# A projection in order of time, one operation per tap, and PSUM banks handed from x to z

### What is the reference?

```python
mod = (_silu(L0_c) @ L0_wmod).reshape(4, 6, 1, -1)          # sa, ca, ga, sb, cb, gb
h = _layernorm(x) * (1 + ca) + sa
xn = _layernorm(h, ln_gamma, ln_beta)
xz = jnp.einsum('bld,ed->ble', xn, W_in)                    # 128 -> 2 * 256
x_part, z = jnp.split(xz, 2, axis=-1)
x_conv = silu(causal_depthwise_conv(x_part, conv_w, conv_b))  # 4 taps along time
state = state @ A.T + x_part_t @ Bm.T                       # scan over 1024 steps, 16 states
out_t = (x_conv_t + state @ Cm) * sigmoid(z_t)
x = x + ga * (h + out @ W_out.T)
h = _layernorm(x) * (1 + cb) + sb
x = x + gb * moe(h)                                         # 16 experts, 128 rows per expert
```

### What was edited?

- The products for x write PSUM in order of time (chunk, then step), each from half of the chunks and all eight steps. A channel half of a batch is one two-bank tile of PSUM, `pair`.
- `u`, `conv` follow in order of time, so a tap is one operation over 1,024 - s columns.
- Channel half 1 of batches 0 to 2 is not copied to `u`: VectorE's taps read it from PSUM, and the next batch's first x product waits for `conv_done`. Half 0, and all of the last batch, are copied by ScalarE; those two banks then receive the z products of the same batch.
- The z products write pairs of steps interleaved, and the seed, the state products and the output projection read or write with matching strides.
- The state products of a batch come after its second z product, in the last batch before its first x product; filler for batches 1 and 2 and after the last batch is gone, and the order of ScalarE's work and of VectorE's work during the scan is changed.

```diff
...
-        bank = [ctx.enter_context(nc.psum_tensor(f"bank{i}", [P, W], F32)) for i in range(8)]
+        low = [ctx.enter_context(nc.psum_tensor(f"bank{i}", [P, W], F32)) for i in range(2)]
+        pair = [ctx.enter_context(nc.psum_tensor(f"pair{i}", [P, 2 * W], F32)) for i in range(2)]
+        high = [ctx.enter_context(nc.psum_tensor(f"bank{i}", [P, W], F32)) for i in range(6, 8)]
+        bank = low + [pair[i][:, h * W:(h + 1) * W] for i in range(2) for h in range(2)] + high
...
-        u = over_u[:, 0:M * STEPS * CH].rearrange("p (m j c) -> p m j c", m=M, j=STEPS)
+        u = over_u[:, 0:M * STEPS * CH].rearrange("p (m t) -> p m t", m=M)
...
+        def x_pair(b, m):
+            return pair[(b + m) % 2]
+
+        def z_tile(b, k):
+            if b == B - 1 and k >= M:
+                return y_bank
+            return pair[b % 2][:, (k % 2) * W:(k % 2 + 1) * W]
+
+        def x_copied(b, m):
+            return b == B - 1 or m == 0
...
-                    act.activation(sc_bank[q][:, :].rearrange("p (m t) -> p m t", m=M),
-                                   conv[:, :, b, q * QC:(q + 1) * QC], ACT.Silu).then_inc(silu_done, 1)
+                    steps = conv[:, :, b, :].rearrange("p m (c j) -> p m c j", j=STEPS)[:, :, :, 2 * q:2 * q + 2]
+                    act.activation(sc_bank[q][:, :].rearrange("p (m c k) -> p m c k", m=M, k=2), steps, ACT.Silu
+                                   ).then_inc(silu_done, 1)
...
-                    for hf in range(2):
-
-                        n += 1
-                        act.wait_ge(xz_mm, n)
-                        if b > 0:
-                            act.wait_ge(conv_done, 2 * (b - 1) + m + 1)
-                        src = xz_bank[(n - 1) % 4]
-                        tiles = src[:, :].rearrange("p (j c) -> p j c", c=CH)
-                        act.activation(u[:, m, hf * HALF:(hf + 1) * HALF, :], tiles, ACT.Copy)
-                        act.activation(conv[:, m, b, hf * W:(hf + 1) * W], src[:, :], ACT.Identity,
-                                       scale=conv_w[:, CONV_TAPS * (m + 1) - 1:CONV_TAPS * (m + 1)],
-                                       bias=conv_b[:, m:m + 1]).then_inc(xz_read, 1)
-                        if b in (1, 2) and m + hf == 1:
-                            power_step(b, m)
-                    if b + 2 < B and m == 0:
-                        first_norm(b + 2, m)
...
+            def first_tap(b, m):
+
+                if b > 0 and m == 0:
+                    act.wait_ge(conv_done, 2 * (b - 1) + 1)
+                for h in range(2):
+                    act.wait_ge(xz_mm, 8 * b + 2 * m + h + 1)
+                    src, half = x_pair(b, m)[:, h * W:(h + 1) * W], slice(h * W, (h + 1) * W)
+                    if x_copied(b, m):
+                        act.activation(u[:, m, half], src, ACT.Copy)
+                    act.activation(conv[:, m, b, half], src, ACT.Identity,
+                                   scale=conv_w[:, CONV_TAPS * (m + 1) - 1:CONV_TAPS * (m + 1)],
+                                   bias=conv_b[:, m:m + 1]).then_inc(xz_read, 1)
+
+            def gate(b, k):
+
+                hf, m = k // M, k % M
+                act.wait_ge(xz_mm, 8 * b + 4 + k + 1)
+                act.activation(gate_z[:, m, b, hf * W:(hf + 1) * W], z_tile(b, k)[:, :], ACT.Tanh, scale=0.5
+                               ).then_inc(xz_read, 1)
+
+            for b in range(B - 1):
+                if b == 1:
+                    first_norm(b + 2, 0)
+                first_tap(b, 0)
+                if b == 0:
+                    first_norm(b + 2, 0)
+                else:
+                    power_step(b, 0)
+                first_tap(b, 1)
+                if b > 0:
+                    power_step(b, 1)
+                gate(b, 0)
+                if b > 0:
+                    power_step(b, 2)
+                act.wait_ge(tr_done, 2 * (b + 1))
+                second_norm_half(b + 1, 0)
+                gate(b, 1)
+                second_norm_half(b + 1, 1)
+                transposed(b + 1, 0)
+                transposed(b + 1, 1)
+                gate(b, 2)
+                if b == B - 2:
+                    act.wait_ge(pow_mm, 12)
+                    act.activation(last_pad[:, :, PAD:], small_bank[:, 0:2 * (P + S)].rearrange(
+                        "p (r t) -> p r t", r=2), ACT.Copy).then_inc(pow_ready, 1)
+                gate(b, 3)
+
+            b = B - 1
+            first_tap(b, 0)
+            first_tap(b, 1)
+            gate(b, 0)
+            gate(b, 1)
+            act.wait_ge(xz_read, 8 * b + 4)
             seed(0)
+            gate(b, 2)
+            act.wait_ge(xz_read, 8 * b + 6)
             seed(1)
+            gate(b, 3)
...
             pe.wait_ge(in_win, 16)
-            for b in range(B):
-                for hf in range(2):
-                    if b > 0:
-                        pe.wait_ge(xnt_ready, 2 * (b - 1) + hf + 1)
-                    if b == 0 and hf == 1:
-                        keep_busy(y_bank, P, P, P)
-                    elif 0 < b < B - 1:
-                        keep_busy(tr_bank[hf], *((W, P, P) if hf == 0 else (P, P, P)))
-                    pe.wait_ge(xn_ready, 2 * b + hf + 1)
-                    for k in range(HALF):
-                        ins = pe.transpose(tr_bank[hf][:, k * P:(k + 1) * P], xn[:, hf * HALF + k, :],
-                                           ident[:, :])
-                    ins.then_inc(tr_done, 1)
-                n = 8 * b
-
...
+            def x_part(b, m, h):
+
+                if h == 0:
+                    if b == 0:
                         pe.wait_ge(raw_ready, B)
-                    return xz_bank[n % 4]
-
-                def x_part(m, hf):
-                    pe.wait_ge(xnt_ready, 2 * b + hf + 1)
-                    pe.matmul(take_bank(n)[:, :], win_t[:, m * P:(m + 1) * P],
-                              xn_t[:, b % 2, hf * HALF:(hf + 1) * HALF, :], start=True, stop=True
-                              ).then_inc(xz_mm, 1)
-
-                x_part(0, 0)
-                n += 1
-                x_part(0, 1)
-                n += 1
-                if b in (1, 2):
-                    power_product(b, 0)
-
+                    elif m == 0:
+                        pe.wait_ge(conv_done, 2 * b)
+                    else:
+                        pe.wait_ge(xz_read, 8 * b)
+                pe.wait_ge(xnt_ready, 2 * b + 2)
+                chunks = slice(h * (CH // 2), (h + 1) * (CH // 2))
+                by_step = x_pair(b, m)[:, :].rearrange("p (c j) -> p j c", j=STEPS)
+                pe.matmul(by_step[:, :, chunks], win_t[:, m * P:(m + 1) * P], xn_t[:, b % 2, :, chunks],
+                          start=True, stop=True).then_inc(xz_mm, 1)
+
+            def z_part(b, k):
+
+                hf, m = k // M, k % M
+                if k >= 2:
+                    pe.wait_ge(xz_read, 8 * b + (k + 3 if b < B - 1 else 7 * (k - 2)))
+                elif x_copied(b, 0):
+                    pe.wait_ge(xz_read, 8 * b + 2)
+                else:
+                    pe.wait_ge(conv_done, 2 * b + 1)
+                by_pair = z_tile(b, k)[:, :].rearrange("p (q c i) -> p q i c", q=2, i=2)
+                steps = xn_t[:, b % 2, hf * HALF:(hf + 1) * HALF, :].rearrange("p (q i) c -> p q i c", q=2)
+                pe.matmul(by_pair, win_t[:, INNER + m * P:INNER + (m + 1) * P], steps, start=True, stop=True
+                          ).then_inc(xz_mm, 1)
+
+            def into_state(b):
+
+                pe.wait_ge(xnt_ready, 2 * b + 2)
                 if b == 0:
                     pe.wait_ge(pow_ready, 6)
                     pe.wait_ge(const_ready, 5)
                                     xn_t[:, b % 2, i, :], start=(i == 0), stop=(i == STEPS - 1))
                 ins.then_inc(scan_in, 1)
-                for hf in range(2):
-                    x_part(1, hf)
-                    n += 1
-                    if b in (1, 2) and hf == 0:
-                        power_product(b, 1)
-                    if b == B - 1:
-                        scan_product(hf)
-                for k in range(2 * M):
-                    hf, m = k // M, k % M
-                    pe.matmul(take_bank(n)[:, :], win_t[:, INNER + m * P:INNER + (m + 1) * P],
-                              xn_t[:, b % 2, hf * HALF:(hf + 1) * HALF, :], start=True, stop=True
-                              ).then_inc(xz_mm, 1)
-                    n += 1
-                    if b in (1, 2) and k == 0:
-                        power_product(b, 2)
-                    if b == 2 and k == 2:
-                        pe.wait_ge(pow_ready, 12)
-                        pe.wait_ge(const_ready, 7)
-                        for r in (1, 2):
-                            ins = pe.matmul(small_bank[:, (r - 1) * (P + S):r * (P + S)], select_last[:, :],
-                                            powers[:, r, :], start=True, stop=True)
-                        ins.then_inc(pow_mm, 1)
-                    if b == B - 1:
```

(178 more changed lines are left out.)

### What did one profiled run look like?

One profiled execution on the slowest core, in us unless ns is written; L12 is line 12 of the kernel. 1 busy time (PEld: TensorE's weight loads), 2 busy tenths in 40 slices (PEclk: granted clock), 3 DMA queues, 4 the chain that ended last, 5 costly groups with the idle time before them and its releaser, 6 DMA issues.

```text
span 186.5 us, 4074 instructions
## 1 busy us (share of the span) xinstructions
PE 166.1 (89%) x1404; PEld 118.3 (63%) x1404; DVE 144.0 (77%) x446; ACT 111.1 (60%) x263; POOL 95.4 (51%) x113
## 2 busy tenths in 40 slices
PE   0597899999999999998889999997787999899993
PEld 0364464664665675597767884343436898799992
DVE  3599999999999699979999996798697734142092
ACT  3197989999989953560689977440432553544200
POOL 5476849509414000393999995000578875672400
PEclk9999999999999999999999999999999999999999
DMA  5978850000000000003763334780111122114857
GB/s 135 340 232 249 264 160 0 0 0 0 0 2 0 4 0 0 4 4 111 211 246 112 118 112 164 246 259 6 29 47 42 56 46 42 18 18 150 284 198 276
DMA packets 15076, 19.51 MB, mean 105 GB/s; under 512 B 2512, under 2 KB 9936, under 8 KB 15056
## 3 DMA queue, kind: packets, MB, share of 16 engines
q1 hardware_dynamic: 13968, 17.94, 29.3%
q0 software_dynamic: 1088, 1.31, 3.5%
HBM read 12.69 MB, written 6.55 MB: 103 GB/s over the span
## 4 chain that ended last, share of the span: by engine, by line
PE 47%; DVE 15%; issue 12%; ACT 10%; POOL 9%; DMA 5%; SPq 1%; POOLq 0%; DVEq 0%
PE bank L1100 9%; POOL gate_z L501 6%; PE bank L882 6%; PE bank L1119 5%; PE bank L998 4%; PE bank L910 4%; DVE st L1177 3%; ACT xn L544 3%; PE bank L897 3%; PE bank L1084 3%; DMA y<-in_w_mod 2%; PE bank L984 2%; ACT xhat L544 2%; POOL rstd L410 2%; PE bank L970 2%
## 5 line engine op out<-in xcount | busy, mean ns | idle before, releaser
L410 POOL TENSOR_TENSOR rstd<-var,minus_half 128x4 f32<-128x4 f32 (+1 forms) x20 | 23.7, 1185 | 26.7 <-DVE var L1185 21.6
L1203 DVE SCALAR_TENSOR_TENSOR conv<-over_u,vec,conv 128x127 f32<-128x127 f32 (+5 forms) x48 | 35.1, 777 | 0.5
L501 POOL DMA_INDIRECT gate_z<-norm_rows,slot_row x16 | 16.7, 1043 | 20.8 <-DVE slot_row L1407 16.2
L767 PE MATMUL bank<-win_t,ident 128*128 128x128 f32 (+1 forms) x86 | 25.1, 424 | 0.0
L767 PEld LDWEIGHTS bank<-win_t,ident 128*128 128x128 f32 x86 | 12.9, 191 | 8.3 <-issue 7.9
L544 ACT ACTIVATE xhat<-hs,neg_shift,rstd 128x128 f32<-128x128 f32 x28 | 11.5, 482 | 10.6 <-POOL neg_shift L412 9.4
L882 PE MATMUL bank<-xn_t,win_t 128*128 128x512 f32 x32 | 16.3, 616 | 1.0 <-ACT xn_t L569 1.0
L998 PE MATMUL bank<-over_w,y 128*128 128x128 f32 x128 | 16.3, 281 | 0.8 <-DVE y L1329 0.8
L998 PEld LDWEIGHTS bank<-over_w,y 128*128 128x128 f32 x128 | 15.0, 191 | 2.4 <-DVE y L1329 1.4
L1100 PE MATMUL bank<-gate_z,conv 128*128 128x128 bf16 x288 | 16.4, 219 | 0.0
L1100 PEld LDWEIGHTS bank<-gate_z,conv 128*128 128x128 bf16 x288 | 16.2, 98 | 0.2 <-issue 0.2
(11 more groups left out here) (231 smaller groups left out, 381.5 us busy)
## 6 DMA issues: line engine op xcount, KB each, us to landing
experts<-in_w SPq DMA_DIRECT2D x24, 128.0 KB, 3.1
norm_rows<-xhat SPq DMA_DIRECT2D x8, 256.0 KB, 2.1
sum_rows<-hs SPq DMA_DIRECT2D x8, 256.0 KB, 2.3
hs<-sum_rows SPq DMA_DIRECT2D x8, 256.0 KB, 6.8
out<-hs SPq DMA_DIRECT2D x7, 256.0 KB, 2.6
xs<-in_x SPq DMA_DIRECT2D x3, 512.0 KB, 6.9
over_u<-in_w SPq DMA_DIRECT2D x9, 128.0 KB, 2.6
over_c<-in_w SPq DMA_DIRECT2D x6, 128.0 KB, 2.7
```

What stands on the lines that cost most here:

```text
L410: ins = pool.tensor_tensor(r, var[:, kind, b, j0:j0 + n], minus_half[:, 0:n], ALU.pow)
L501: pool.indirect_dma_start(out=picked[:, t // B, t % B, :], out_offset=None, in_=norm_rows, in_offset=bass.IndirectOffsetOnAxis(ap=slot_row ...
L767: pe.matmul(dest[:, 0:n], ident[:, :], win_t[:, 0:n], start=True, stop=True)
L1203: ins = dve.scalar_tensor_tensor(out=out, in0=seen, scalar=tap, in1=out, op0=ALU.mult, op1=ALU.add)
```

### How long did it take before?

| | us |
|---|---|
| median of the runs before | 189.27 |
| the profiled execution | 188.33 |
| its span | 186.5 |
| PE busy | 166.1 (89%) |
| DVE busy | 144.0 (77%) |
| ACT busy | 111.1 (60%) |
| POOL busy | 95.4 (51%) |

### What was predicted before the run?

The prediction took VectorE's period between 36 and 61 us as the bound, falling from 13.8 to about 12.0 us. Its terms, 2.5 + 2.0 - 0.9 + 0.7 = 4.3 us saved, gave 185.0 us, range 182.0 to 189.0.

### Faster or slower?

The kernel now needs 1.6% more time.

The changed kernel takes 192.07 us (median of four runs, 191.58 to 193.56) against 189.42 us before (188.82 to 189.69). The ratio is 1.0158 with a 95% interval of [1.0094, 1.0221]: it is slower, by about 2.7 us. The interval lies wholly above 1, but it leaves open whether the loss reaches 2%. A few executions of the kernel before were in a slower state (192.07 to 192.79 us); they are left out of the ratios but not of the medians, so a ratio need not equal the quotient of two medians.

The account below looks back on a forecast made before the run.

Parts of the forecast that it names:

- VectorE's period is the bound: Batches between 36 and 61 us: VectorE's period sets the pace and falls from 13.8 to about 12.0 us.
- The new wait of the x products for VectorE's last tap of the previous batch: Start of each next batch's x products: this wait makes VectorE's period, about 12.0 us, a hard bound.
- The size of the tap: VectorE's taps: one operation of 1.13 us replaces a pair spanning 1.39 us, so six take about 6.8 us.
- the 2.5 us that the last batch's transposed tiles were to gain: Last batch, before the scan: its transposed tiles should be ready near 59 us instead of 61.5.
- The state products first: Last batch: state products ahead of its four x products, where two stood before them, start the scan 2 us earlier.
- The extra projection product: Scan's path: about one projection product more, costing 0.94 us.
- The single tap on the path: Tap on the path at 83.01 us: one operation instead of two taking 2.44 us, saving about 0.7 us.
- The strides: Gated stage's eight projects: stride-two weight loads might add 0.7 us each, 5.6 us, giving 190.6 us; slower overall had chance 0.13.

### Why was the prediction wrong?

**The main cause.** The prediction gave 185.0 us and the kernel took 192.07. In batches 1 and 2 TensorE does three small products that double the powers of A. The change put the third of them behind the second z product and the eight state products (those that make the scan's input), while ScalarE still copies its result ahead of the next batch's norms. That closes a ring: the norms on ScalarE lead over the transposes to TensorE's x products, z products, state products and this power product, and from there back to ScalarE's copy and the next norms. ScalarE waits 2.30 us for the product in each of the two batches, and the last batch's norms start at 60.00 us instead of 57.19. With that product moved back to its place after the first z product, and everything else of the change kept, the kernel took 189.37 us: 2.70 us less, all of the measured loss (0.9991 of the kernel before, interval 0.9959 to 1.0022). Below, "with the power product early" means this kernel. The kernel before with only that product moved two z products later went from 189.74 to 191.55 us.

**The step that failed first** was that VectorE's period is the bound: its load was put at 12.0 us a batch, TensorE's products at 11.3 us, and so nothing of TensorE's could matter. The sum for VectorE was 0.9 us too low (its own work is about 12.9 us a batch), but that isn't the main failure: these sums speak of loads and not of order. The ring through the power product took 13.75 us with every engine on it partly idle. The diff shows the move, and the prediction didn't follow what stands behind that product on ScalarE.

**The new wait of the x products for VectorE's last tap of the previous batch**, called a hard bound, bound nothing in batch 2 of the changed kernel: the taps ended at 49.39 us and the x products started at 51.63. With ScalarE copying both channel halves of every batch, so that this wait is gone, the norms still came 14.73 and 13.74 us apart (14.71 and 13.75 in the changed kernel), and the kernel took 193.85 us. Only with the power product early did it come forward, for 0.33 us.

**The size of the tap.** An operation over about 1,020 columns was estimated at 1.13 us; it takes 1.28, and starts every 1.28 to 1.30 us. The saving was put at 1.8 us a batch; it is 8.75 - 7.75 = 1.0, and 0.8 in the next batch (8.52 - 7.75). Most of that looks like what an operation costs whatever its length: with every tap cut in two again, into pieces of about 512 columns, six taps took 0.9 us more.

**Where the gain went, once the ring is open.** With the power product early, VectorE has the last batch's variance at 54.5 us, 0.9 us earlier than before. But the longer tap that starts just then holds GpSimd: the power took 1.97 us instead of 1.03, and the second of its two small operations 0.43 instead of 0.20. The norms start at 57.17 against 57.19 before. So of the 2.5 us that the last batch's transposed tiles were to gain, nothing is left here. With every tap also cut into two pieces of about 0.7 us the power took 1.43 us, but VectorE's taps were 0.9 us a batch longer and the kernel took 190.84 us (one run).

**The state products first**, that is the last batch's state products ahead of its x products, were to give another 2 us. With the power product early, the norms start at the same time as before and the scan's input is copied at 64.68 instead of 65.36: 0.7 us. Of the missing 1.3 us, 0.6 were never there to gain: the state products need both halves of the transposed tiles, and in the kernel before the two x products ahead of them started at 61.55, when only the first half was there (the second came at 62.17). Another 0.4 went as z products and a tanh are now interleaved with the transposes of the two halves, so that the second half comes at 62.54, and 0.3 as the state products take 2.05 us of the chain instead of 1.78.

**The further terms.** The extra projection product was to cost 0.9 us during the scan. It didn't: from the copy of the input to the finished state it is 13.6 us both before (65.36 to 78.95) and with the power product early (64.68 to 78.30). The cost came one step later. The single tap on the path took 1.51 us instead of 2.44, 0.9 us better where 0.7 was forecast, but the second unit's gating now waits 0.85 us more, for the last z product, which stands on TensorE between the products of the first two units with the finished state. From the finished state to the first sum it is 6.4 us both times.

**The strides**, named as the way to slower, are real and small. The sixteen output-projection products of a unit, with weights at every second column, take 2.08 us instead of 1.98; with neighbouring columns put back they take 1.98. That is 0.8 us over eight units if all stood on the path. With the power product early, the first sum of the gated stage is 0.7 us ahead of the kernel before, and the first maximum of the routing only 0.3 us; the 0.4 us between are about what the stride costs. From the first unit's transposes to the last unit's norm the changed kernel takes 20.5 us, and 20.1 with neighbouring columns put back. The 0.7 us per unit feared was seven times too much.

**Not settled:** with the power product early, the routing starts 0.3 us ahead of the kernel before and the last sum starts 0.2 us behind (183.55 against 183.37 us). The path there is eleven indirect reads on GpSimd and the transfer behind the last: the reads sum to 12.12 us against 11.81, the transfer takes 2.64 against 2.51. That is 0.4 of the 0.5 us, in a stage that the change doesn't touch. TensorE's granted clock fell to 0.57 between 131 and 135 us in that run, but no work of TensorE is on this stretch of the path. Why the reads took longer is open, and the runs of this kernel differ by more (188.87 to 190.08 us).

### What carries over to other kernels?

When a diff reorders one engine's queue, list for each moved instruction who waits for it and what stands behind that waiter in its own queue. A product that takes 0.3 us and feeds nothing urgent can set the period of the whole pipeline. Compare the period with each engine's load: if all are below it, look for a ring and not for a busy engine. And when operations of one engine are joined, ask which engine was getting through in the gaps.

### What did the runs show of the hardware?

**GpSimd waits for the VectorE operation that is running.** The power -1/2 took 1.01 us when it started with VectorE idle, 1.97 us when started 0.17 us into a tap of 1.28 us, and 1.43 us when started 0.17 us into one of about 0.7 us. These taps read both tensors from SBUF. Taps that read one of them from PSUM don't hold it. In the changed kernel four norms on GpSimd took 2.80 us: the first, beside a tap from SBUF, 1.51 us, and the other three, beside taps from PSUM, 0.44 us each. With every tap reading from SBUF the same four took 6.21 us, between 1.41 and 1.93 each (and 4.57 us beside the shorter SBUF operations of the kernel before). GpSimd in the changed kernel:

```profile
44.29 2.80 POOL L451 TENSOR_SCALAR xhat<-xs,neg_mean,rstd 128x128 f32<-128x128 f32 x4
```

By the Trainium skill, page "SBUF — State Buffer", section "SBUF: two separate sides", a VectorE operation with two SBUF inputs and a GpSimd operation that reads SBUF contend for a port pair that whichever starts first holds for its whole instruction. Where VectorE starts first the traces agree, for both kinds of tap. They don't show GpSimd holding VectorE: where the power started 0.28 us ahead of a tap from SBUF, that tap took its usual 1.28 us, and beside the norms of 6.21 us no tap took more than 1.39.

**A strided write to PSUM was free here.** The x products write every eighth column and take 612 ns in the mean; writing neighbouring columns they took 616 ns. The Trainium skill, page "PSUM — Partial Sum Buffer", section "Specifications (TRN2)", says that any non-contiguous pattern slows matmuls significantly. For these fp32 products of 512 columns the trace differs, and the measurement decides.

**Strides elsewhere cost a little.** ScalarE's seed, reading pairs out of eight columns of SBUF, takes 632 instead of 589 ns in the mean.
